# Attention in steps of two head pairs: where q and k go, how the output projection adds up, and where VectorE's jobs stand

## The chip, the cores and the metric

One core of a Trainium2 chip runs the whole kernel. The metric is the device time of one execution in microseconds (us), the median over three runs. The kernel is written engine by engine: TensorE (PE, with its weight loads PEld), VectorE (DVE), ScalarE (ACT), GpSimd (POOL) and SyncE (SP, which issues transfers) each have their own instruction stream, and semaphores order them.

## What is computed

The input is 16 sequences of 256 tokens of width 128. Each of three layers is a residual: a routed feed-forward layer with 8 experts, an attention with 16 heads of 64, and the routed layer again.

```python
x = x + 0.5 * _L0_ffn_ref(_layernorm(x), ...)
x = x + _L0_attn_ref(_layernorm(x), ...)
x = x + 0.5 * _L0_ffn_ref(_layernorm(x), ...)

q = einsum('bsd,hdk->bhsk', x, w_q); k = ...; v = ...
scores = einsum('bhqk,bhmk->bhqm', q, k) * scale
weights = softmax(scores, axis=-1)
z = einsum('bhqm,bhmk->bhqk', weights, v)
z = reshape(transpose(z)) @ w_o          # out: x + z
...
logits = tokens @ gate_weight.T          # routed layer: top-1 of 8 experts
rank = number of earlier tokens with the same expert; keep = rank < CAPACITY
out = residual + weight * expert(token)
```

## The kernel before

The first routed layer takes the first 122 us, the last experts the last 50 us. Between them stands the attention, which also computes the normalisation and the routing for the second routed layer. It works through 16 batches (one is one sequence of 256 tokens), and a batch through 8 head pairs `p`; two batches form one turn of a hardware loop. In one pair TensorE does, in this order:

- `pe_g`: q and k of the next pair into the bank `PJ`, three products of 256 columns for each (a high and a low part of the weights and of the activations, L1005 to L1007);
- the scores of this pair, four products into two banks `SC` (L1101). The two heads use different halves of the array's rows;
- `pe_v`: a quarter of V into the right half of the bank `Z` (L1035 to L1037);
- the transposes of the probabilities of two pairs ago into `PT[0]` and `PT[1]` (L1021), and between the two halves a job of the batch that also uses `PJ` (table `MIDDLE`: the transposes of the next batch's input, the output projection of the whole batch before, the routing's transposes, logits and ranks);
- probabilities times V of three pairs ago into the left half of `Z` (L1123). The heads use different halves of the array's columns.

`take` makes each user of `PJ` wait until the user before it has been read out. ScalarE copies q and k out of `PJ` (L716), computes the exponentials (L721, four of 256 columns a pair, each followed by a read of its sum), and copies V (L749), the even half of the transposed probabilities (L769) and the result z twice (L735 `zh`, L736 `zf`). VectorE takes the row maxima of the scores (L868, `nbias`), the reciprocals of the sums (L877), copies the odd half of the transposes (L902), and does the small steps of the normalisations and of the routing (`dve_var`, `route_pick`, `route_final`, `prep_x1y`). GpSimd multiplies the probabilities by the reciprocals (L639, 1024 columns), subtracts `zh` from `zf` (L625) and sends tokens to their experts' slots (L353). `X`, `V`, `probT` and the tiles named `shared` are the same memory under several names, which is why the trace calls V and the transposed probabilities X, and the probabilities shared.

Of the kernel before, what the change touches and what calls it, by code (L numbers as in the profile page):

```python
# [13 lines left out]
P = 128  # L14
# [17 lines left out]
NV = 4 * BT  # L32
# [7 lines left out]
def macaron_kernel(nc, x, w_q, w_k, w_v, w_o, gate, gamma, beta, wi, wo, ident_in, before_in, ebase_in, rev_in,  # L40
                   noslot_in, tokid_in, empty_in, out):
# [15 lines left out]
    with ctx:  # L57
# [14 lines left out]
        noslot = sb("noslot", [P, GT])  # L72
# [18 lines left out]
        class Routing:  # L91
# [3 lines left out]
            def __init__(self, f, n, ring):  # L95
                self.n, self.ring = n, ring
                small = ("mean", "diff", "m2", "var", "amul", "lmax",
                         "cmax", "rank", "base", "keep", "den", "rden", "d1", "d2", "d3")
                wide = ("dlt", "exl", "cand", "hotf", "lg", "rkp", "rk", "rsel", "bsel")
# [5 lines left out]
                self.tiles["rstd"] = [sb(f"r{f}_rstd{q}", [P, 2 * n]) for q in range(ring)]  # L105
                self.tiles["st"] = [sb(f"r{f}_st{q}", [P, n, 6]) for q in range(ring)]
                self.tiles["cadd"] = [sb(f"r{f}_cadd{q}", [P, n]) for q in range(ring)]
                self.tiles["tot"] = [sb(f"r{f}_tot{q}", [P, NE]) for q in range(ring)]
# [30 lines left out]
        c_mean, c_diff, c_m2, c_var, c_vare, c_rs, c_mul, c_add = [  # L139
            sb(f"c_{k}", [P, BT]) for k in ("mean", "diff", "m2", "var", "vare", "rs", "mul", "add")]  # L140
# [24 lines left out]
        zf = [sb(f"zf{i}", [P, SEQ]) for i in range(2)]  # L165
# [17 lines left out]
        for f in range(2):  # L183
            R.append({k: sem(f"f{f}_{k}") for k in (
                "stats", "var_ready", "rstd_ready", "tok_done", "tT_ps", "tT_ready", "logit_ps",
                "delta_ready", "exl_ready", "hot_ready", "hots", "rank_ps", "seen_done", "final", "dest_ready",
                "scattered", "first", "x_done", "stored", "logit_read", "rank_read", "aff", "id_set")})
# [7 lines left out]
        c_stats, c_rstd, c_chain = sem("c_stats"), sem("c_rstd"), sem("c_chain")  # L195
        ya_ready, x_plus_ya = sem("ya_ready"), sem("x_plus_ya")
        yT_ps, yT_hi, yT_lo = sem("yT_ps"), sem("yT_hi"), sem("yT_lo")
        qk_ps, qk_ready = sem("qk_ps"), sem("qk_ready")
# [5 lines left out]
        o_ps, oT_ready, o_back_ps, o_added = sem("o_ps"), sem("oT_ready"), sem("o_back_ps"), sem("o_added")  # L204
# [14 lines left out]
        N_VAR = 7  # L219
        N_FINAL = 11  # L220

        def dve_var(dve, stats, chain_sem, mean, diff, m2, vare, var, base):

            k = base
# [964 lines left out]
```

## Time and profile before

| | |
|---|---|
| median of 3 runs | 822.21 us (821.62 to 823.81) |
| profiled execution: its own time | 822.5 us |
| span of its instructions | 820.0 us |
| TensorE busy | 760.7 us |
| VectorE busy | 582.7 us |
| ScalarE busy | 590.3 us |
| GpSimd busy | 471.6 us |
| mean granted clock of TensorE | 0.957 |

The span runs from the first instruction to the last one; the own time holds 2.5 us more, around it. Matmuls are pipelined and their ends are modelled, so two starts say more of TensorE's pace than one duration.

### The profile page before, as it was taken

Reading aid. Unit: us, or ns where it says so; the run is one execution under the profiler, and the core shown is the slowest. Engines: PE = TensorE matmul, PEld = TensorE weight load, DVE = VectorE, ACT = ScalarE, POOL = GpSimd, SP = SyncE. Lnnn points to the kernel's source line nnn. Section 1 sums busy time; section 2 is a strip of 40 time slices with the busy share of each in tenths; the row PEclk is TensorE's granted clock in tenths of the full one; section 3 lists DMA queues with packets and bytes.
Section 4 is the critical chain, followed back from the end, with each engine's and each line's share of the span. In section 5 each row is a group of like instructions: output and inputs, shape, how many; then the busy total and the mean of one; then the engine's idle time right before and its main releaser. Section 6 shows DMA issues by size and latency. Waiting matters only on the chain.

```text
span 820.0 us, 18238 instructions
## 1 busy us (share of the span) xinstructions
PE 760.7 (93%) x5674; PEld 572.6 (70%) x5674; DVE 582.7 (71%) x1700; ACT 590.3 (72%) x1854; POOL 471.6 (58%) x397
## 2 busy tenths in 40 slices
PE   5864979999999999999999999999999999998794
PEld 3833946777777777777777777777777777776384
DVE  6751528568787787878787877877888787857362
ACT  3651318879788888887888888797978888886231
POOL 4773524655656566656565757565666566565243
PEclk8575999999999999999999999999999999999897
DMA  8951510000000000000000000000000000000130
GB/s 237 327 179 57 174 50 6 3 7 2 28 2 26 2 26 0 26 1 23 0 23 8 12 6 10 7 11 8 10 9 7 9 1 9 2 9 1 53 91 26
DMA packets 38051, 30.48 MB, mean 37 GB/s; under 512 B 4539, under 2 KB 34958, under 8 KB 37985
## 3 DMA queue, kind: packets, MB, share of 16 engines
q1 hardware_dynamic: 32448, 23.14, 9.8%
q0 software_dynamic: 4096, 5.94, 2.2%
q10 hardware_dynamic: 1440, 0.69, 0.3%
q8 instruction: 21, 0.34, 0.2%
q14 instruction: 46, 0.37, 0.1%
HBM read 15.41 MB, written 18.97 MB: 42 GB/s over the span
## 4 chain that ended last, share of the span: by engine, by line
PE 54%; issue 16%; POOL 16%; DVE 7%; DMA 3%; ACT 2%; ACTq 1%; POOLq 0%; DVEq 0%; SPq 0%
PE SC L1101 10%; PE Z L1123 9%; PE PT L1021 7%; POOL shared L639 7%; PE PJ L1005 4%; POOL zl L625 4%; POOL disp L353 3%; PE Z L1035 3%; PE PJ L1043 2%; PE PJ L1006 2%; PE PJ L1007 2%; PE PJ L1044 2%; PE PJ L1045 2%; ACT shared L721 1%; PE PJ L414 1%
## 5 line engine op out<-in xcount | busy, mean ns | idle before, releaser
L639 POOL TENSOR_TENSOR shared<-shared,rsum 128x1024 f32<-128x1024 f32 x128 | 243.0, 1898 | 232.3 <-DVE rsum L877 190.9
L721 ACT ACTIVATE shared<-SC,nbias 128x256 f32<-128x256 f32 x512 | 236.9, 473 | 0.0
L868 DVE TENSOR_REDUCE nbias<-SC 128x2 f32<-128x512 f32 x256 | 164.4, 683 | 88.9 <-PE SC L1101 88.9
L1021 PE MATMUL PT<-ident,shared 128*128 128x128 f32 x1024 | 148.0, 274 | 2.6 <-POOL shared L639 2.6
L1101 PE MATMUL SC<-QK 64*128 64x256 f32 x1024 | 145.2, 402 | 0.8 <-ACT shared L721 0.8
L1123 PE MATMUL Z<-X 128*64 128x256 f32 x1024 | 138.8, 392 | 0.2 <-ACT zf L736 0.2
L1021 PEld LDWEIGHTS PT<-ident,shared 128*128 128x128 f32 x1024 | 117.3, 142 | 3.7 <-POOL shared L639 3.7
L721 ACT ACTIVATION_READ_ACCUMULATOR shared<-SC,nbias 128x1 f32 x512 | 105.7, 206 | 0.0
L716 ACT ACTIVATE QK<-PJ 128x512 f32<-128x512 f32 x128 | 76.5, 598 | 39.7 <-PE PJ L1007 39.7
L1101 PEld LDWEIGHTS SC<-QK 64*128 64x128 f32 x1024 | 88.2, 186 | 23.3 <-issue 1.3
L625 POOL TENSOR_TENSOR zl<-zf,zh 128x256 fp32r<-128x256 f32 x128 | 93.5, 731 | 6.8 <-ACT zf L736 6.7
L1123 PEld LDWEIGHTS Z<-X 128*64 128x64 f32 x1024 | 62.2, 136 | 40.1 <-issue 21.6
L902 DVE COPY X<-PT 128x512 f32<-128x512 f32 x128 | 87.0, 680 | 1.7 <-PE PT L1021 1.7
L769 ACT ACTIVATE X<-PT 128x512 f32<-128x512 f32 x128 | 77.4, 605 | 1.7 <-PE PT L1021 1.7
L735 ACT ACTIVATE zh<-Z 128x256 fp32r<-128x256 f32 x128 | 49.3, 385 | 33.2 <-PE Z L1123 29.6
L1005 PEld LDWEIGHTS PJ<-yTh,wqh 128*128 128x128 f32 x128 | 23.8, 186 | 50.7 <-issue 25.0
L749 ACT ACTIVATE X<-Z 128x256 f32<-128x256 f32 x128 | 49.2, 384 | 7.1 <-PE Z L1037 1.5
L1035 PEld LDWEIGHTS Z<-wvh,yTh 128*128 128x128 f32 x128 | 23.8, 186 | 42.4 <-issue 42.1
L877 DVE RECIPROCAL rsum<-sums 128x4 f32<-128x4 f32 x128 | 22.6, 176 | 42.1 <-ACT shared L721 41.4
L1005 PE MATMUL PJ<-yTh,wqh 128*128 128x256 f32 x128 | 49.0, 383 | 1.9 <-DVE yTl L856 1.0
L1035 PE MATMUL Z<-wvh,yTh 128*128 128x256 f32 x128 | 49.5, 387 | 0.0
L736 ACT ACTIVATE zf<-Z 128x256 f32<-128x256 f32 x128 | 48.5, 379 | 0.0
(175 smaller groups left out, 1557.7 us busy)
## 6 DMA issues: line engine op xcount, KB each, us to landing
disp<-empty SPq DMA_DIRECT2D x8, 516.0 KB, 6.8
wqk<-disp SPq DMA_DIRECT2D x12, 258.0 KB, 2.9
X<-in_x_dram SPq DMA_DIRECT2D x4, 512.0 KB, 6.9
ewo<-in_wo_dram SPq DMA_DIRECT2D x8, 256.0 KB, 8.3
x_dram<-shared SPq DMA_DIRECT2D x4, 512.0 KB, 7.4
X<-in_wi_dram SPq DMA_DIRECT2D x8, 256.0 KB, 5.6
shared<-x_dram SPq DMA_DIRECT2D x16, 128.0 KB, 2.1
out_dram<-r_row SPq DMA_DIRECT2D x16, 128.0 KB, 1.8
```

Of the source, the lines that this page charges most:

```text
L625: nc.gpsimd.tensor_tensor(zl[:, zp, :], zf[zp % 2][:], zh[:, zp, :].bitcast(F32), ALU.subtract).then_inc(z_lo, 1)
L639: nc.gpsimd.tensor_tensor(v, v, bc(rsum[q][:], SEQ), ALU.mult).then_inc(prob_ready, 1)
L716: nc.scalar.activation(QK[p % 2][:], PJ[:], ACT.Copy).then_inc(qk_ready, 1)
L721: ins = nc.scalar.activation(prob[p % 4][:, h, c, :], SC[p % 2][h][:, c * SEQ:(c + 1) * SEQ], ACT.Exp, bias=nbias[p % 4][:, k:k + 1], accu ...
L769: nc.scalar.activation(probT[tp % 2][0].rearrange("p j q -> p (j q)"), PT[0][:], ACT.Copy).then_inc(pT_even, 1)
L868: nc.vector.tensor_reduce(nbias[p % 4][:, 2 * h:2 * h + 2], SC[p % 2][h][:].rearrange("p (c k) -> p c k", c=2), AX.X, ALU.max, negate=True ...
L902: nc.vector.tensor_copy(probT[tp % 2][1].rearrange("p j q -> p (j q)"), PT[1][:]).then_inc(pT_odd, 1)
L1005: nc.tensor.matmul(o, hi[:, pair], yTh[par][:], start=True, stop=False)
L1021: ins = nc.tensor.transpose(PT[h][:, j * SEQ + c * P:j * SEQ + (c + 1) * P], prob[tp % 4][:, h, c, j * P:(j + 1) * P], ident[:])
L1035: nc.tensor.matmul(VPS, yTh[par][:, t], wvh[:, part], start=True, stop=False)
L1101: ins = nc.tensor.matmul(SC[p % 2][h][:, c * SEQ:(c + 1) * SEQ], QK[p % 2][head, c * P:(c + 1) * P], QK[p % 2][head, SEQ:2 * SEQ], start=T ...
L1123: ins = nc.tensor.matmul(Z[DK * h:DK * h + DK, 0:SEQ], V[:, j, (2 * zp + h) * DK:(2 * zp + h + 1) * DK], probT[zp % 2][h][:, j, :], start= ...
```

## The change

A batch is now four steps `s` of two pairs. Each score bank is put to a second use once its exponentials are done: q and k of the next step's even and odd pair go into `SC[0][0]` and `SC[0][1]` (`QKPS`), V of the step into `SC[1][0]` (`VPS`), and the batch's jobs into `SC[1][1]` (`MB`, with `RIGHT`, `LOGITS`, `RANKS`). `Z` holds z of two pairs, and `PJ` holds the output projection alone, to which `pe_o` adds two pairs in each step. TensorE waits for counts of `exp_done` ahead of each use of a score bank.

The copies get wider (V, `zh` and `zf` of 512 columns instead of twice 256), VectorE copies q and k of the odd pair (`qk_odd`), ScalarE computes x + y (`x_plus_y`, until now VectorE's `prep_x1y`). The variances come from `bn_aggr` instead of arithmetic on the halves; the routing reads logits and ranks from PSUM directly and takes fewer small steps; the constant `noslot` is gone. The routing of a batch (statistics, norm, logits, pick, final) runs three pairs later than before, from step 0 to step 3 of the second batch after its own; GpSimd no longer holds back a normalisation until the routing's final step is done, but only the subtraction behind it.

```diff
@@ TensorE
+            def batch(b, par):
+                for s in range(NS):
...
+                        pe.wait_ge(qk_even, k + 1)
+                        pe.wait_ge(qk_odd, k + 1)
+                            pe.wait_ge(exp_done, 2 * g - 2)
+                        pe_scores(b, 2 * s)
+                            pe.wait_ge(v_ready, k)
+                            pe.wait_ge(exp_done, 2 * g)
+                        wait_mb_free(b)
+                        pe_scores(b, 2 * s + 1)
+                    if valid(zb):
+                        pe_z(zb, zs)
+                    if valid(nb):
+                        pe.wait_ge(exp_done, 2 * g + 1)
+                        pe_qk(nb, 2 * ns, par if ns else 1 - par)
+                        pe.wait_ge(exp_done, 2 * g + 2)
+                        pe_qk(nb, 2 * ns + 1, par if ns else 1 - par)
+                    if valid(tb):
+                        pe_transpose_probs(tb, 2 * ts)
+                    if valid(b):
+                        pe.wait_ge(exp_done, 2 * g + 3)
+                        pe_v(b, s, par)
+                        pe.wait_ge(exp_done, 2 * g + 4)
...
+                    middle(b, s, par)
+                    if valid(ob):
+                        pe_o(ob, os_)
+                    if valid(tb):
+                        pe_transpose_probs(tb, 2 * ts + 1)
@@ VectorE, step 3 of a batch
+                    if s == 3 and valid(b - 2):
+                        route_pick(dve, 1, b - 2)
+                        route_weight(dve, 1, b - 2)
+                    if valid(b):
+                        inverse_sums(b, 2 * s)
+                        inverse_sums(b, 2 * s + 1)
+                    if valid(nb):
+                        qk_copy(nb, 2 * ns + 1)
+                    if valid(tb):
+                        probT_odd(tb, 2 * ts)
...
+                    if s == 3 and valid(b - 2):
+                        read_ranks(dve, 1, b - 2, RANKS)
+                    if s == 3 and valid(b - 1):
+                        add_attention(b - 1, 1 - par)
+                    if s == 3 and valid(b - 2):
+                        route_final(dve, 1, b - 2)
+                    if valid(tb):
+                        probT_odd(tb, 2 * ts + 1)
@@ GpSimd
-                    if p == 3 and valid(b - 2):
-                        pool.wait_ge(R[1]["x_done"], b - 1)
-                        pool.wait_ge(R[1]["dest_ready"], b - 1)
-                    if valid(pb):
-                        pool.wait_ge(rsum_ready, at(pb, pp) + 1)
+                    if valid(b):
+                        normalise(b, 2 * s)
+                        normalise(b, 2 * s + 1)
+                    if s == 3 and valid(b - 2):
+                        pool.wait_ge(R[1]["x_done"], b - 1)
+                        pool.wait_ge(R[1]["dest_ready"], b - 1)
+                    if valid(zb):
+                        z_low(zb, zs)
```

TensorE's stream before, in the loop, from V of an odd pair through its transposes and z to q and k of the next pair (L1035 to L1037 are V, L1021 the transposes, L1123 is z):

```order
L1101 MATMUL SC10<-QK1 128x256
L1101 MATMUL SC11<-QK1 128x256
L1035 MATMUL Z<-wvh,yTh0 128x256 [waits z_ready]
L1036 MATMUL Z<-wvl,yTh0 128x256
L1037 MATMUL Z<-wvh,yTl0 128x256
L1016 REGISTER_ALU
L1021 MATMUL PT0<-ident,shared1 128x128 [waits pT_even,prob_ready]
L1021 MATMUL PT0<-ident,shared1 128x128 x3
L1021 MATMUL PT1<-ident,shared1 128x128 [waits pT_odd]
L1021 MATMUL PT1<-ident,shared1 128x128 x3
L1123 MATMUL Z<-X 64x256 [waits v_ready,pT_odd,pT_even]
L1123 MATMUL Z<-X 64x256 x3
```

TensorE's stream of the changed kernel, from the start of a step to its z (L1067 are the scores of both pairs, L1108 is z of the step before last):

```order
L1163 REGISTER_ALU
L1166 ISA [waits qk_odd,qk_even]
L1067 MATMUL SC00<-QK0 128x256 [waits exp_done]
L1067 MATMUL SC01<-QK0 128x256
L1067 MATMUL SC00<-QK0 128x256
L1067 MATMUL SC01<-QK0 128x256
L1067 MATMUL SC10<-QK1 128x256 [waits yT_lo,f1_tT_ready,exp_done,v_ready]
L1067 MATMUL SC11<-QK1 128x256
L1067 MATMUL SC10<-QK1 128x256
L1067 MATMUL SC11<-QK1 128x256
L1108 MATMUL Z<-X 64x256 [waits v_ready,z_ready,pT_odd,pT_even]
L1108 MATMUL Z<-X 64x256 x7
```

The scores of two pairs now stand together, and z of two pairs behind them with nothing between. The waits for the transposed halves, which stood after each pair's transposes, stand at z of the next step.

VectorE's stream before, at the end of the routing's final step (L347 `dest`), with the next batch's norm (L841) and the next pair's maxima (L868) behind it:

```order
L346 REGISTER_ALU [waits f1_id_set]
L347 TENSOR_TENSOR r1_dest0<-r1_d30,noslot 128x2 [waits f1_final]
L835 TENSOR_SCALAR c_mul<-c_rs 128x2 [waits c_rstd]
L836 SCALAR_TENSOR_TENSOR c_add<-c_rs,c_mean 128x2
L841 TENSOR_SCALAR shared3<-shared2,c_mean,c_rs 128x128 [waits yT_ps]
L841 TENSOR_SCALAR shared3<-shared2,c_mean,c_rs 128x128
L902 COPY X<-PT1 128x512 [waits z_ps,pT_ps]
L867 ISA
L868 TENSOR_REDUCE nbias0<-SC00 128x2 [waits scores_ps]
L867 REGISTER_ALU
L868 TENSOR_REDUCE nbias0<-SC01 128x2 [waits scores_ps]
```

VectorE's stream of the changed kernel, at the end of step 3 (L341 is `dest`, L910 the copy of the odd pair's transposes, L894 the maxima of the next batch's step 0):

```order
L331 TENSOR_REDUCE r1_rank0<-r1_rsel0 128x2 [waits f1_final]
L332 REGISTER_ALU
L333 TENSOR_SCALAR r1_over0<-r1_rank0 128x2 [waits f1_final]
L335 TENSOR_TENSOR r1_d10<-r1_rank0,r1_base0 128x2
L336 SCALAR_TENSOR_TENSOR r1_row0<-r1_rank0,r1_half0 128x2
L338 REGISTER_ALU
L340 REGISTER_ALU [waits f1_slot,f1_final]
L341 TENSOR_TENSOR r1_dest0<-r1_d10,r1_over0 128x2 [waits f1_id_set]
L910 COPY X<-PT1 128x512 [waits z_ps,pT_ps]
L893 ISA
L894 TENSOR_REDUCE nbias0<-SC00 128x2 [waits scores_ps]
```

The final step now ends right before the copy for which the next step's z waits, and the maxima of the next step stand behind both.

ScalarE's stream before, for one pair (L716 the copy of q and k, L721 exponentials, L749 V, L769 the even half of the transposes):

```order
L713 REGISTER_ALU
L715 ISA [waits qk_ps]
L716 ACTIVATE QK0<-PJ 128x512 [waits scores_ps]
L742 ISA
L745 REGISTER_ALU [waits bias_ready]
L721 ACTIVATE shared0,sums0<-SC00,nbias0 128x256 [waits pT_ps]
L721 ACTIVATE shared0,sums0<-SC00,nbias0 128x256
L749 ACTIVATE X<-Z 128x256 [waits v_ps]
L721 ACTIVATE shared0,sums0<-SC01,nbias0 128x256 x2
L766 REGISTER_ALU
L769 ACTIVATE X<-PT0 128x512 [waits z_ps,pT_ps]
```

ScalarE's stream of the changed kernel, the last three quarters of a step's exponentials (L728) and the copy of q and k behind them (L718):

```order
L728 ACTIVATE shared0,sums0<-SC01,nbias0 128x256 [waits pT_ps,bias_ready]
L728 ACTIVATE shared0,sums0<-SC01,nbias0 128x256
L722 ISA
L725 REGISTER_ALU [waits bias_ready]
L728 ACTIVATE shared0,sums1<-SC10,nbias1 128x256 [waits pT_ps]
L728 ACTIVATE shared0,sums1<-SC10,nbias1 128x256
L722 REGISTER_ALU
L728 ACTIVATE shared0,sums1<-SC11,nbias1 128x256 [waits pT_ps,bias_ready]
L728 ACTIVATE shared0,sums1<-SC11,nbias1 128x256
L715 REGISTER_ALU
L717 ISA [waits qk_ps]
L718 ACTIVATE QK0<-SC00 128x512 [waits scores_ps]
```

The copy of q and k, which stood ahead of a pair's exponentials, now stands behind all eight exponentials of a step.

## Rows read from the trace of the kernel before

**Rows 1.** The page: busy time by engine, then the granted clock in 40 slices.
```profile
PE 760.7 (93%) x5674; PEld 572.6 (70%) x5674; DVE 582.7 (71%) x1700; ACT 590.3 (72%) x1854; POOL 471.6 (58%) x397
...
PEclk8575999999999999999999999999999999999897
```

**Rows 2.** Windows: PE, PEld, DVE, ACT, POOL busy (instructions), clock, DMA share, GB/s.
```profile
154.00:714.00 560.00, 558.02 (x4265) 417.03 (x4265) 445.68 (x1201) 472.32 (x1548) 342.55 (x281) 1.00 0.03 10
```

**Rows 3.** Timeline of TensorE (start us, us): four scores groups L1101.
```profile
121.51 0.70 PE L1101 MATMUL SC<-QK 64*128 64x256 f32 x4
...
193.02 1.13 PE L1101 MATMUL SC<-QK 64*128 64x256 f32 x8
...
710.08 1.13 PE L1101 MATMUL SC<-QK 64*128 64x256 f32 x8
...
743.63 0.70 PE L1101 MATMUL SC<-QK 64*128 64x256 f32 x4
```

**Rows 4.** Timeline of TensorE: one pair from q and k to q and k.
```profile
316.29 0.39 PE L1005 MATMUL PJ<-yTh,wqh 128*128 128x256 f32 x1
316.51 0.28 PE L1006 MATMUL PJ<-yTh,wql 128*128 128x256 f32 x1
...
317.19 1.13 PE L1101 MATMUL SC<-QK 64*128 64x256 f32 x8
318.26 0.39 PE L1035 MATMUL Z<-wvh,yTh 128*128 128x256 f32 x1
...
318.71 1.04 PE L1021 MATMUL PT<-ident,shared 128*128 128x128 f32 x8
319.68 1.08 PE L1123 MATMUL Z<-X 128*64 128x256 f32 x8
320.70 0.39 PE L1005 MATMUL PJ<-yTh,wqh 128*128 128x256 f32 x1
```

**Rows 5.** Timeline of TensorE: first product of an output projection, transposes behind it.
```profile
328.43 0.38 PE L1043 MATMUL PJ<-zh,woh 128*128 128x256 f32 x1
...
331.36 0.60 PE L1021 MATMUL PT<-ident,shared 128*128 128x128 f32 x4
```

**Rows 6.** Timeline: scores, maxima, exponentials; from the page two copies of 512.
```profile
312.39 1.13 PE L1101 MATMUL SC<-QK 64*128 64x256 f32 x8
...
313.55 1.29 DVE L868 TENSOR_REDUCE nbias<-SC 128x2 f32<-128x512 f32 x2 [2.03 <-PE SC L1101]
...
319.20 0.47 ACT L721 ACTIVATE shared<-SC,nbias 128x256 f32<-128x256 f32 x1
...
319.64 0.47 ACT L721 ACTIVATE shared<-SC,nbias 128x256 f32<-128x256 f32 x1
...
L716 ACT ACTIVATE QK<-PJ 128x512 f32<-128x512 f32 x128 | 76.5, 598 | 39.7 <-PE PJ L1007 39.7
L902 DVE COPY X<-PT 128x512 f32<-128x512 f32 x128 | 87.0, 680 | 1.7 <-PE PT L1021 1.7
```

**Rows 7.** Timeline of GpSimd and VectorE: a small instruction beside a normalisation.
```profile
306.61 1.90 POOL L639 TENSOR_TENSOR shared<-shared,rsum 128x1024 f32<-128x1024 f32 x1 [0.33 <-DVE rsum L877]
...
307.03 1.49 DVE L272 TENSOR_SCALAR r_amul<-r_rstd 128x2 f32<-128x2 f32 x1
```

**Rows 8.** Timeline of VectorE and GpSimd: end of a routing, normalisation behind it.
```profile
329.74 0.17 DVE L331 TENSOR_TENSOR r_rsel<-r_rk,r_hotf 128x16 f32<-128x16 f32 x1
...
330.81 0.16 DVE L347 TENSOR_TENSOR r_dest<-r_d,noslot 128x2 int32<-128x2 f32 x1
331.19 1.93 POOL L639 TENSOR_TENSOR shared<-shared,rsum 128x1024 f32<-128x1024 f32 x1 [2.89 <-DVE r_dest L347]
```

**Rows 9.** Timeline of VectorE behind the last batch.
```profile
761.98 0.49 DVE L244 BATCH_NORM_STATS2 r_st<-shared 128x6 f32<-128x128 f32 x2
...
764.83 0.60 DVE L279 TENSOR_SCALAR r_row<-shared,r_mean,r_rstd 128x128 f32<-128x128 f32 x2
...
770.89 0.16 DVE L347 TENSOR_TENSOR r_dest<-r_d,noslot 128x2 int32<-128x2 f32 x1
```

More of the change, by code:

```diff
@@ L96, in __init__ @@
                 self.n, self.ring = n, ring
[L97 to L99 removed]
+                small = ("amul", "lmax",
+                         "cmax", "rank", "base", "over", "den", "rden", "half", "d1")
+                wide = ("dlt", "exl", "cand", "rk", "rsel", "bsel")
                 self.tiles = {k: [sb(f"r{f}_{k}{q}", [P, n]) for q in range(ring)] for k in small}
@@ L323, in route_final, with read_ranks @@
+        def read_ranks(dve, f, i, ranks):
+            r, s, n = rt[f], R[f], rt[f].n
+            fin, b = s["final"], i * N_FINAL
+            dve.wait_ge(s["rank_ps"], i + 1)
             if is_first(i):
@@ new lines, in pe_v @@
+            def pe_v(b, s, par):
+                part = slice(s * SEQ, (s + 1) * SEQ)
+                for j in range(BT):
+                    t = slice(j * P, (j + 1) * P)
+                    o = VPS[:, j * SEQ:(j + 1) * SEQ]
+                    nc.tensor.matmul(o, yTh[par][:, t], wvh[:, part], start=True, stop=False)
+                    nc.tensor.matmul(o, yTh[par][:, t], wvl[:, part], start=False, stop=False)
+                    ins = nc.tensor.matmul(o, yTl[par][:, t], wvh[:, part], start=False, stop=True)
+                ins.then_inc(v_ps, 1)
@@ new lines, in pe_z @@
+            def pe_z(b, s):
+                k = step_of(b, s)
+                pe.wait_ge(pT_even, at(b, 2 * s) + 2)
+                pe.wait_ge(pT_odd, at(b, 2 * s) + 2)
+                pe.wait_ge(v_ready, k + 1)
+                if not is_step0(b, s):
+                    pe.wait_ge(z_ready, k)
+                for i in range(2):
+                    p = 2 * s + i
+                    for j in range(2):
+                        for h in range(2):
+                            ins = nc.tensor.matmul(
+                                Z[DK * h:DK * h + DK, i * SEQ:(i + 1) * SEQ],
+                                V[:, j, (2 * p + h) * DK:(2 * p + h + 1) * DK],
+                                probT[i][h][:, j, :], start=j == 0, stop=j == 1)
+                ins.then_inc(z_ps, 1)
@@ new lines, in pe_o @@
+            def pe_o(b, s):
+                k = step_of(b, s)
+                pe.wait_ge(z_lo, k + 1)
+                if s == 0 and not is_first(b):
+                    pe.wait_ge(oT_ready, b)
+                for p in (2 * s, 2 * s + 1):
+                    nc.tensor.matmul(OPS, woh[:, p, :], zh[:, p, :], start=p == 0, stop=False)
+                    nc.tensor.matmul(OPS, wol[:, p, :], zh[:, p, :], start=False, stop=False)
+                    ins = nc.tensor.matmul(OPS, woh[:, p, :], zl[:, p, :], start=False, stop=p == NPAIR - 1)
+                ins.then_inc(o_part, 1)
```

650 lines of the change are left out of this document (308 added, 342 removed).

## The prediction, made before the changed kernel was run

> **What bounds the kernel now.** First the page: TensorE is busy for 760.7 of 820.0 us, and the granted clock is at its upper level (2.4 GHz, a 9 in every slice) through the whole attention [rows 1]. Then the windows: from 154 to 714 us TensorE is busy for 558.02 of 560 us, ScalarE for 472, VectorE for 446, GpSimd for 343 [rows 2]. Such a 99.7% could still hide waits, since ends are modelled, so the starts decide. The scores groups of 193.02 and 710.08 lie 13 batches apart: 39.77 us a batch [rows 3]. Inside a pair [rows 4], starts follow one another without a hole: q and k take 0.90, scores 1.07, V 0.45, transposes 0.97, z 1.02, together 4.41 us. A batch is 8 x 4.41 = 35.3, the output projection 2.93 [rows 5], and 1.6 for the small jobs and their edges. So TensorE's own stream sets the batch, and nobody else does. Only that stream's length, or a wait put into it, can move the attention.
>
> **What TensorE's stream contains besides products.** In [rows 5] 24 products of 256 columns take 2.93 us. The first start-to-start in a q and k group is 0.22 [rows 4], and (2.93 - 0.22) / 23 = 0.118 is what one product costs. So the first one pays 0.10 more. Six products are 0.81, but scores start after 0.90: 0.09 more where the shape of the array's use changes (128 rows to 64). Scores and z are four products whose two heads run side by side, 8 records each; I take 0.84 for their streaming (0.21 for each of four passes), which leaves 0.23 of edges in 1.07 and 0.18 in 1.02. Behind V the transposes start without an edge: 318.71 - 318.26 = 0.45 = 0.22 + 2 x 0.118. Edges therefore come where whole-array work meets half-array work, four times a pair, eight times in two pairs. Waits and register instructions that stand at V-to-transposes cost nothing there.
>
> **The new step, without stalls.** Two pairs: scores 1.07 + 0.84 = 1.91; z 1.02 + 0.84 = 1.86; q and k 0.81 + 0.70 = 1.51; transposes 0.87 (0.97 less the edge); V, now six products in a whole-array run, 0.70; two pairs of output projection 0.70; transposes 0.97. Sum 8.52 us, against 2 x 4.41 + 2.93 / 4 = 9.55 before. The gain of 1.03 is five edges fewer. Four steps are 34.1. The batch's jobs (input transposes, routing transposes, logits, ranks, transposes of the projection) remain; I take 1.2 of today's 1.6: **35.3 a batch** if nothing stalls. The place that no row shows is z right behind scores. I count both edges there; if a change from halves by row to halves by column cost nothing, a step would be 0.15 shorter, 10 us in 64 steps. The Trainium skill ("TensorEngine Tiling (Array Packing)", Key Properties) says that a change of tiling mode drains TensorE; by it the edge stays and the sum with it.
>
> **Do the others keep up in a plain step?** Time from the step's first score. Maxima start at 1.16 and come every 0.61 (two in 1.29, one 0.68) [rows 6]: done at 1.85, 2.45, 3.1, 3.7. Exponentials start at 1.91, 0.45 apart [rows 6]; eight end at 5.5. The copy of q and k (0.60) is done at 6.1, `zh`, even transposes, V and `zf` follow at about 0.49 each. VectorE inverts the sums at 5.8 and has copied q and k of the odd pair (0.68) at 6.6. The next scores are due at 8.5, so both copies are hidden with 1.9 to spare, and so are the new count waits: the third exponential pair is done at 4.8, V is due at 6.1. This slack is the cover for the exponentials now standing in one block; if a step were under 6.2 they would set it.
>
> **Where it stalls: step 3.** After its maxima (3.7) VectorE does pick and weight, but the sum over experts waits for an exponential that ScalarE does behind the copy of q and k (6.3). So the reciprocals come at 7.1 to 7.3, the copy of q and k ends at 7.9, and that of the first odd transposes at 8.5, for which the second transposes wait: 0.3 us lost, the step takes 9.2. GpSimd normalises 1.90 each [rows 7] from 7.3 to 9.2 and from 9.2 to 11.1. VectorE meanwhile reads the ranks, adds the attention (done 9.3) and starts `route_final`. In [rows 7] a small instruction of VectorE lasts 1.49 because it starts 1.48 before a normalisation ends; undisturbed such ones take 0.16 [rows 8]. Before, GpSimd waited for `dest` with its normalisation (2.89 idle) [rows 8], so from L331 to the end of L347 took 1.23. Now nothing holds it back, and one of the small instructions stands until 11.1; `dest` is done at about 12.0 and the copy of the odd transposes behind it at 12.7. The Trainium skill ("SBUF — State Buffer", Who interferes with whom) says that a VectorE instruction with two SBUF inputs contends with GpSimd's reads and a reduction never does; the trace agrees in L272's 1.49 us, which falls under its two-port rule.
>
> **Step 0.** It starts at 9.2 of the step before, so these two jobs end at 3.6 in its own time. z needs that copy: TensorE stands from 1.9 to 3.7. The maxima start at 3.6 in place of 1.16, and statistics of two batches (two in 0.49 [rows 9], four 0.85) stand between the pairs' maxima, so the odd exponentials run from 6.5 to 8.3. ScalarE then copies q and k, `zh` and the even transposes until 9.9, for which the second transposes wait from 9.4. With the odd half behind them the step ends at about 10.9 or 11.0: 2.4 over 8.52. `bn_aggr` has no row; between the small ones' 0.16 and the statistics' 0.28 [rows 9] I take 0.2, and it moves the stall by under 0.3.
>
> A batch: 34.1 + 1.2 + 0.3 + 2.4 = **38.0**, 1.8 less than 39.8.
>
> **The sum.** Fourteen batches from the third on: 14 x -1.8 = -25.2. First two: 71.5 now (121.51 to 193.02) [rows 3]; without earlier pairs' work steps take 6.7, 7.6, 7.8, 8.5, then 8.6, 8.8, 8.6, 8.8, sum 65.4: -6.1. Edges: step 0 of the third batch has no routing before it (-1.8), and the last scores now stand 8.2 before their batch's end instead of 6.3 (-1.8, rounded). Tail: today the last `dest` ends at 771.05, 27.4 behind the last scores [rows 3, 9]. Now z of the last step starts only at 18.2 of the last step's clock (a step late, and two pairs behind GpSimd), its low part is ready at 23.3, the projection's transposes at 25.3; then the routing of the 15th batch ends (27.3), scatters (29.7), and only then GpSimd raises the last batch's power (30.8), whose token rows wait for that scatter (31.5). From there to `dest` 6.06 before [rows 9], 5.6 now: 37.1, less 0.95 for the odd scores, 36.2: +8.8. Head: one constant less to load, -0.5. Total -25.2 - 6.1 - 3.6 + 8.8 - 0.5 = -26.6. From the profiled execution's 822.5 that is 795.9; it stands 0.3 above the median of 822.21, so **795.6 us**.
>
> **Rivals.** (a) *No hold.* If `route_final` gets through beside GpSimd, `dest` ends near 10.5, z waits 0.1 and step 0 takes 9.3: 36.3 a batch, -1.7 x 14 = -24 more: **772**. For it: no row shows the final step's instructions beside two normalisations, and one that starts just as the first ends may slip in. Against: L272's row.
> (b) *A second hold.* If two small ones each wait for a normalisation of their own, 1.9 more a batch: 795.6 + 27 = **822**, no change. Against: the second normalisation is the last before GpSimd waits for `dest`.
> (c) *Slower: waits stop the weight loads.* A step has six places where like work meets like behind count waits (scores-scores, q-q, q-transposes, transposes-V, V-projection, projection-transposes), with up to four waits at the second scores. If each paid the 0.10 of a first product, 0.6 x 64 = 38: **834**. It decides from 26.6 / 64 = 0.42 a step. Against: V-to-transposes carries two waits and a register instruction today and pays nothing.
> (d) *The step does not shorten at all*, since a loop through the copies binds it: it would need a copy later than 8.5, and 6.6 is what I find.
>
> **Chances and range.** Forecast (a batch of 37 to 39; 782 to 808) 0.48; (a) 0.27; between forecast and (b), 808 to 819, 0.11; (b) 0.04; (c) and (d) 0.10. A difference under 0.3% (2.5 us) can't be told from none. Faster 0.86, same 0.04, slower 0.10. The range reaches from (a) less 4 for what the unseen edge gives, 768, to 813, half way into the stalls of (b).
>
> **What would show it.** Scores groups 8.5 apart in a plain step, 9.2 from step 3 to step 0, and 10.9 behind it; 38.0 a batch. Right: first q and k product to z's shape with 0.09 edges only where the shape changes; a VectorE instruction of `route_final` of 1 to 2 us ending with a normalisation; z of step 0 waiting for VectorE's copy. Wrong: TensorE pauses inside scores or between like groups (c), or no long small one (a). The sum fails first if the hold of step 3 is mis-sized, since it carries 2.4 x 14 = 34 us.

## The result, and the profile of the changed kernel

| | before | after |
|---|---|---|
| median | 822.0 us (821.62 to 823.81, 4 runs) | 793.49 us (793.43 to 795.91, 4 runs) |
| profiled execution, span | 820.0 us | 791.4 us |
| a batch, scores to scores | 39.77 us (mean of 13) | 37.98 us (mean of 12, from the fourth on) |

The ratio is 0.9656 (95% interval 0.9633 to 0.9679): 28.5 us faster. The forecast was 795.6. The page of after, beside [rows 1] (busy time by engine, granted clock in 40 slices, then three of the costliest groups with the idle time ahead of them):

```profile
PE 705.6 (89%) x5674; PEld 579.5 (73%) x5674; DVE 501.7 (63%) x1512; ACT 531.8 (67%) x1630; POOL 459.8 (58%) x333
...
PEclk9575999999999999999999999999999999999897
...
L1108 PE MATMUL Z<-X 128*64 128x256 f32 x1024 | 125.1, 386 | 22.0 <-DVE X L910 10.8
L1082 PE MATMUL PT<-ident,shared 128*128 128x128 f32 x1024 | 136.0, 275 | 5.4 <-ACT X L738 5.3
L1067 PE MATMUL SC<-QK 64*128 64x256 f32 x1024 | 127.9, 389 | 2.1 <-DVE QK L889 1.8
```

TensorE runs the same 5674 products and is busy for 55 us less. Inside the attention it now waits, nearly all of it ahead of z and of the transposes. A plain step in the timeline of TensorE in after (L1058 begins q and k, L1092 V, L1121 the projection):

```profile
440.12 2.00 PE L1067 MATMUL SC<-QK 64*128 64x256 f32 x16
442.04 1.95 PE L1108 MATMUL Z<-X 128*64 128x256 f32 x16
443.92 0.38 PE L1058 MATMUL SC<-yTh,wqh 128*128 128x256 f32 x1
...
445.45 1.04 PE L1082 MATMUL PT<-ident,shared 128*128 128x128 f32 x8
446.24 0.36 PE L1092 MATMUL SC<-wvh,yTh 128*128 128x256 f32 x1
...
447.35 0.37 PE L1121 MATMUL PJ<-zh,woh 128*128 128x256 f32 x1
...
448.15 1.20 PE L1082 MATMUL PT<-ident,shared 128*128 128x128 f32 x8
449.28 2.00 PE L1067 MATMUL SC<-QK 64*128 64x256 f32 x16
```

Scores 1.92, z 1.88, q and k 1.53: two pairs' worth without a hole, where [rows 4] has a change of shape on either side of each. The next step is the one that stalls. GpSimd and VectorE there, in the timeline of after:

```profile
447.28 3.74 POOL L620 TENSOR_TENSOR shared<-shared,rsum 128x1024 f32<-128x1024 f32 x2 [6.66 <-DVE rsum L903]
...
448.76 0.17 DVE L323 TENSOR_TENSOR r_seen<-SC,r_seen 128x8 f32<-128x8 f32 x1
448.84 0.42 DVE L916 TENSOR_TENSOR shared<-SC,shared 128x256 f32<-128x256 f32 x1
449.18 1.88 DVE L329 TENSOR_TENSOR r_rsel<-r_rk,r_hot 128x16 f32<-128x16 f32 x1
...
451.71 0.16 DVE L341 TENSOR_TENSOR r_dest<-r_d,r_over 128x2 int32<-128x2 f32 x1
451.82 0.69 DVE L910 COPY X<-PT 128x512 f32<-128x512 f32 x1
452.43 1.28 DVE L894 TENSOR_REDUCE nbias<-SC 128x2 f32<-128x512 f32 x2
```

And TensorE in the same step:

```profile
452.61 1.95 PE L1108 MATMUL Z<-X 128*64 128x256 f32 x16 [1.33 <-issue]
...
459.02 1.06 PE L1082 MATMUL PT<-ident,shared 128*128 128x128 f32 x8 [0.54 <-ACT X L738]
460.01 2.00 PE L1067 MATMUL SC<-QK 64*128 64x256 f32 x16
```

`r_rsel`, a VectorE multiplication of 128 by 16 elements that takes 0.17 elsewhere, stands for 1.88 us (I call that the hold): it starts as the second of the two normalisations starts (half of 3.74 behind 447.28, at 449.15) and ends with it (451.02). `dest` and the copy of the odd transposes follow, and TensorE, done with its scores at 451.2, begins z at 452.61. This step takes 10.73 us. The hold stands ahead of z in step 0 of every batch from the fourth to the 15th (1.88 or 1.89 us), and z then waits 1.33 to 1.48 us.

### The profile page after: what moved, and what is told of

Same layout as the page of the kernel before. It is cut to its first block and busy times, and to the rows that moved or that the text cites. A ratio compares the mean times of both kernels' runs of the same rounds, so it can differ in the third digit from the quotient of the medians.

```text
span 791.4 us, 18074 instructions
## 1 busy us (share of the span) xinstructions
PE 705.6 (89%) x5674; PEld 579.5 (73%) x5674; DVE 501.7 (63%) x1512; ACT 531.8 (67%) x1630; POOL 459.8 (58%) x333
## 5 line engine op out<-in xcount | busy, mean ns | idle before, releaser
L728 ACT ACTIVATE shared<-SC,nbias 128x256 f32<-128x256 f32 x512 | 234.6, 481 | 115.6 <-DVE nbias L894 115.6
L894 DVE TENSOR_REDUCE nbias<-SC 128x2 f32<-128x512 f32 x256 | 160.3, 683 | 23.3 <-PE SC L1067 20.6
L1108 PE MATMUL Z<-X 128*64 128x256 f32 x1024 | 125.1, 386 | 22.0 <-DVE X L910 10.8
L1067 PE MATMUL SC<-QK 64*128 64x256 f32 x1024 | 127.9, 389 | 2.1 <-DVE QK L889 1.8
L1108 PEld LDWEIGHTS Z<-X 128*64 128x64 f32 x1024 | 70.1, 137 | 69.4 <-issue 42.6
L910 DVE COPY X<-PT 128x512 f32<-128x512 f32 x128 | 87.9, 687 | 50.3 <-PE PT L1082 50.2
L1067 PEld LDWEIGHTS SC<-QK 64*128 64x128 f32 x1024 | 94.1, 186 | 21.3 <-issue 12.1
L728 ACT ACTIVATION_READ_ACCUMULATOR shared<-SC,nbias 128x1 f32 x512 | 109.2, 213 | 0.0
L625 POOL TENSOR_TENSOR zl<-zf,zh 128x512 fp32r<-128x512 f32 x64 | 81.2, 1268 | 27.9 <-DVE r_dest L341 12.9
L748 ACT ACTIVATE zh<-Z 128x512 fp32r<-128x512 f32 x64 | 40.8, 637 | 8.5 <-PE Z L1108 8.5
L889 DVE COPY QK<-SC 128x512 f32<-128x512 f32 x64 | 44.0, 688 | 3.5 <-PE SC L1060 1.8
L1058 PE MATMUL SC<-yTh,wqh 128*128 128x256 f32 x128 | 43.0, 336 | 2.8 <-ACT shared L728 1.9
L1058 PEld LDWEIGHTS SC<-yTh,wqh 128*128 128x128 f32 x128 | 24.1, 188 | 27.6 <-issue 20.4
L248 POOL TENSOR_TENSOR r_rstd<-r_vars,mhalf 128x4 f32<-128x4 f32 (+1 forms) x20 | 28.3, 1417 | 26.2 <-DVE r_vars L241 26.2
L348 POOL DMA_INDIRECT disp<-r_row,r_dest x32 | 32.4, 1014 | 18.9 <-DVE r_dest L341 11.6
L1092 PE MATMUL SC<-wvh,yTh 128*128 128x256 f32 x128 | 41.4, 323 | 0.0
```

The lines of the kernel that those rows point to most:

```text
L625: nc.gpsimd.tensor_tensor(zl[:, both, :].rearrange("p a q -> p (a q)"), zf[s % 2][:], zh[:, both, :].rearrange("p a q -> p (a q)").bitcast ...
L728: ins = nc.scalar.activation(prob[p % 4][:, h, c, :], SC[p % 2][h][:, c * SEQ:(c + 1) * SEQ], ACT.Exp, bias=nbias[p % 4][:, k:k + 1], accu ...
L889: nc.vector.tensor_copy(QK[1][:], QKPS[1][:]).then_inc(qk_odd, 1)
L894: nc.vector.tensor_reduce(nbias[p % 4][:, 2 * h:2 * h + 2], SC[p % 2][h][:].rearrange("p (c k) -> p c k", c=2), AX.X, ALU.max, negate=True ...
L910: nc.vector.tensor_copy(probT[p % 2][1].rearrange("p j q -> p (j q)"), PT[1][:]).then_inc(pT_odd, 1)
L1058: nc.tensor.matmul(o, hi[:, pair], yTh[par][:], start=True, stop=False)
```

## The experiments

The kernel before gave 823.9 us beside e1 to e4, 823.85 beside e5 to e8 and 822.54 beside e10, for 822.0 beside the changed kernel. Medians of different sessions can so differ by 2 us for one and the same kernel, and the steps are the finer measure. They are read from scores group to scores group; the table behind the experiments has them.

**e1: the wait for `dest` between the two normalisations.**

```diff
                         normalise(b, 2 * s)
-                        normalise(b, 2 * s + 1)
                     if s == 3 and valid(b - 2):
...
                         pool.wait_ge(R[1]["dest_ready"], b - 1)
+                    if valid(b):
+                        normalise(b, 2 * s + 1)
```

> GpSimd waits for the routing's final step ahead of the second normalisation of step 3, so no normalisation runs beside that final step. Theory (the hold of one small VectorE instruction by the second normalisation makes step 0 long): the 1.88 us instruction falls to about 0.17, dest is done 1.7 us earlier, z of step 0 no longer waits for VectorE's copy, step 0 falls from 10.7 to 9.2 to 9.5 us, a batch from 38.0 to 36.6, the time by 14 x 1.4 = 20 us to about 774. Rival (step 0 is long because four statistics stand between its maxima, and the hold only fills a wait): the small instruction gets short as well, but step 0 stays above 10.4 and the time within 3 us of 793.5. Second rival (the later second normalisation is waited for by its transposes a step later): step 0 or 1 gets longer, and the time is over 793.5.

Measured: 770.8 us, ratio 0.9359 (0.9334 to 0.9384). Step 0 is 8.9 to 9.0. The timeline of e1 at the same place:

```profile
439.85 0.17 DVE L329 TENSOR_TENSOR r_rsel<-r_rk,r_hot 128x16 f32<-128x16 f32 x1
439.95 2.00 PE L1068 MATMUL SC<-QK 64*128 64x256 f32 x16
440.68 0.16 DVE L341 TENSOR_TENSOR r_dest<-r_d,r_over 128x2 int32<-128x2 f32 x1
440.78 0.69 DVE L911 COPY X<-PT 128x512 f32<-128x512 f32 x1
441.06 1.89 POOL L620 TENSOR_TENSOR shared<-shared,rsum 128x1024 f32<-128x1024 f32 x1 [1.22 <-DVE r_dest L341]
441.88 1.95 PE L1109 MATMUL Z<-X 128*64 128x256 f32 x16
```

With GpSimd idle for 1.22 us the instruction that stood for 1.88 takes 0.17, and z starts 1.93 behind its scores. The hold is what most of the stall is made of: a batch takes 36.3 us for 38.0, and of the 2.0 us that step 0 had over the 8.60 of e7 below, 0.3 to 0.4 are left. GpSimd pays with a wait, and nobody waits for GpSimd there.

**e2: the final step behind VectorE's copy.**

```diff
-                    if s == 3 and valid(b - 2):
-                        route_final(dve, 1, b - 2)
                     if valid(tb):
                         probT_odd(tb, 2 * ts + 1)
+                    if s == 3 and valid(b - 2):
+                        route_final(dve, 1, b - 2)
```

> VectorE's route_final stands behind the copy of the odd transposes instead of ahead of it, ahead of the maxima all the same. The hold stays. Theory (step 0 loses by two ways, z that waits for the copy and the maxima and exponentials that start late; the later one ends last): z of step 0 no longer waits, the maxima start at about 2.9 instead of 3.2 us of step 0, and since the second transposes wait for ScalarE's copy behind the late exponentials, step 0 only falls from 10.7 to about 10.3 us; 14 x 0.35 = 5 us less, about 788. Rival (the wait of z alone sets step 0): step 0 falls to about 9.3 and the time to about 774, as without the hold.

Measured: 788.69 us, ratio 0.957 (0.9551 to 0.9589). z no longer waits (it starts 1.93 us behind its scores), yet step 0 still takes 10.15 to 10.5: the maxima stand behind the held final step, and with them the exponentials. In the same batch as above they start 2.55 us into the step, where after has 3.15; the hold is 1.05 us now, since `r_rsel` starts later and still ends with the normalisation. Freeing z alone gives back only 4.8 us.

**e4: the statistics behind the third maximum.**

```diff
                         maxima(b, 2 * s)
+                        maxima(b, 2 * s + 1, (0,))
...
-                        maxima(b, 2 * s + 1)
+                        maxima(b, 2 * s + 1, (1,))
```

> In step 0 the four statistics stand behind the third maximum instead of ahead of it. Theory: the odd exponentials of step 0 start when the even ones end, 0.45 us earlier, and since they set when ScalarE copies the even transposes, step 0 falls by 0.4 us: 14 x 0.4 = 5.6 us less, about 788. Rival (z's wait for VectorE's copy sets step 0, the exponentials only follow it): no change, within 1 us of 793.5.

Measured: 790.25 us, ratio 0.9583 (0.9562 to 0.9604); step 0 10.24 and 10.34. The statistics of two batches stood on the path to the odd pair's exponentials and cost 0.4 a batch there. The medians are only 3.2 us apart, but from the first scores to the last the attention is 4.9 us shorter (580.87 for 585.77); the rest lies outside it, where nothing was changed.

**e5: the softmax weight, which waits for ScalarE, behind the ranks.**

```diff
                         route_pick(dve, 1, b - 2)
-                        route_weight(dve, 1, b - 2)
...
                         route_delta(dve, 1, b - 2, LOGITS)
+                    if s == 3 and valid(b - 2):
+                        route_weight(dve, 1, b - 2)
```

> In step 3 route_weight, which waits for an exponential of ScalarE, stands behind the reciprocals and the two copies instead of ahead of them; GpSimd is as in the changed kernel. Theory: the reciprocals of step 3 come at 4 and 5.8 us instead of 7.1, so both normalisations are over by about 8.3 us and the final step behind them is not held; the second transposes of step 3 no longer wait (9.2 to 9.0 us), the final step ends near 10.8 instead of 12.0, step 0 falls from 10.7 to about 9.8; together 1.1 us a batch, 15 us less, about 778. Rival (the hold moves with the list, since the weight's own small instructions now stand beside the normalisations): no small instruction less than 1 us long, step 0 above 10.4, the time within 4 us of 793.5.

Measured: 775.19 us, ratio 0.9418 (0.9399 to 0.9437), a batch 36.46. Step 3 lost its stall (9.0), and step 0 gained more than expected (9.36 instead of 9.8). In the timeline of e5:

```profile
435.69 3.75 POOL L620 TENSOR_TENSOR shared<-shared,rsum 128x1024 f32<-128x1024 f32 x2 [3.81 <-DVE rsum L903]
...
438.55 0.91 DVE L301 TENSOR_TENSOR r_bsel<-r_hot,ebase 128x16 f32<-128x16 bf16 x1
...
440.59 0.17 DVE L329 TENSOR_TENSOR r_rsel<-r_rk,r_hot 128x16 f32<-128x16 f32 x1
```

The reciprocals no longer stand behind the exponential, so both normalisations are over (439.44) when the final step begins. Another product of two SBUF tiles meets their end and loses only 0.74. One wait of 2.00 us, which by itself costs TensorE 0.2, had moved GpSimd's work onto the final step.

**e3: z of two pairs split by q and k.** `pe_z` computes one pair at a call; the second call stands behind `pe_qk` of the odd pair.

```diff
-                        pe_z(zb, zs)
+                        pe_z(zb, zs, 0)
...
                         pe_qk(nb, 2 * ns + 1, par if ns else 1 - par)
+                    if valid(zb):
+                        pe_z(zb, zs, 1)
```

> The same products, but z of the even pair stands behind the scores and z of the odd pair behind q and k, so a step has five changes of the array's shape instead of three. Theory (the new step is shorter because five of eight edges of 0.2 us are gone): 0.4 us more in each step in which TensorE sets the pace, plain steps from 9.05 to 9.45 us, step 0 partly hidden in its stall, in all 20 to 25 us more, about 815. Rival (the gain came from waits that are gone or from the shorter lists of the other engines, and edges are cheap once loads are ahead): plain steps stay within 0.1 of 9.05, the time within 5 us of 793.5.

Measured: 820.93 us, ratio 0.9954 (0.9939 to 0.9969); plain steps 9.65 for 9.05, step 0 unchanged. So a step pays 0.60, not 0.40. TensorE in e3, and the end of the second and of the fourth exponential, the reads of their sums:

```profile
457.01 1.08 PE L1109 MATMUL Z<-X 128*64 128x256 f32 x8
457.87 0.20 ACT L728 ACTIVATION_READ_ACCUMULATOR shared<-SC,nbias 128x1 f32 x1
458.13 0.39 PE L1058 MATMUL SC<-yTh,wqh 128*128 128x256 f32 x1
...
458.77 0.21 ACT L728 ACTIVATION_READ_ACCUMULATOR shared<-SC,nbias 128x1 f32 x1
458.82 0.28 PE L1060 MATMUL SC<-yTl,wkh 128*128 128x256 f32 x1
459.04 0.39 PE L1058 MATMUL SC<-yTh,wqh 128*128 128x256 f32 x1
459.26 0.28 PE L1059 MATMUL SC<-yTh,wql 128*128 128x256 f32 x1
...
459.94 1.08 PE L1109 MATMUL Z<-X 128*64 128x256 f32 x8
460.96 1.10 PE L1082 MATMUL PT<-ident,shared 128*128 128x128 f32 x8
```

Half of z now leads to q and k after 1.12 instead of 1.02, and q of the odd pair comes 0.22 behind the last product of the even one and itself takes 0.22 to the next, where 0.12 is the rule: 0.3 more in all, where two further changes of shape have no part. Both groups wait for the exponentials of their bank. The even one begins 0.06 behind the end of the second read (458.07), the odd one 0.06 behind that of the fourth (458.98). The same 0.05 to 0.06 stand in each of eighteen steps of e3 (those from 151.74 to 256.9 and from 445.43 to 515.1), also in step 0, where both ends come 1.5 us later. So TensorE follows ScalarE there, since it comes half a z earlier in its step than in after. That wait, with the slower start behind it, is 0.3 of the 0.60, and 0.3 is left for two changes of shape where I had 0.40. e3 alone is therefore a poor price for one; e10 has it without this wait.

**e8: nine more waits in each step, all satisfied long before.** Three each at the odd q and k, at V and at the odd transposes.

```diff
+            def idle_waits():
+                for sem_, n in ((wqk_lo, 2), (wv_lo, 1), (wo_lo, 1)):
+                    pe.wait_ge(sem_, n)
...
+                        idle_waits()
                         pe_qk(nb, 2 * ns + 1, par if ns else 1 - par)
```

> Three waits for semaphores that were satisfied long ago are added ahead of three groups that follow work of the same shape (q and k of the odd pair, V, the second transposes), 9 a step. Theory: TensorE's queue is ahead of the array, and what waits cost is hidden up to one product's length (0.12 us), so three in a row of some 0.06 us each show in part: 0.1 to 0.2 us a group, 0.3 to 0.5 a step, 20 to 30 us, about 818. Rival one (waits are free): within 2 us of 793.5. Rival two (a wait stops the loading of weights whenever it stands there, as the third rival of the prediction had it, and the changed kernel pays it already): no further cost beyond the instructions' own time, since the edge is there in both.

Measured: 794.63 us, ratio 0.9645 (0.9627 to 0.9663), steps of 9.05 and 9.06 as in after. The expectation that waits cost something fell, and no row shows the 0.06 us for one wait that it took. All nine stand where a wait stood before, so e8 alone can't say what the first wait at such a place costs; after's plain step can. Between q and k of the even and the odd pair there is such a wait, and the whole group takes 1.53, where a first product of 0.22 and eleven of 0.118 make 1.52. The two together refute rival (c) of the prediction.

**e6: the kernel before, with V and the transposes ahead of the scores.** A pair of TensorE is written in another order, to bring like shapes together.

```diff
                     if valid(b):
+                        pe_v(b, par, p)
+                    pe_transpose_probs(b, p, 0)
+                    if p in MIDDLE:
+                        middle(b, par, p)
+                    pe_transpose_probs(b, p, 1)
+                    if valid(b):
                         g = at(b, p)
```

> The kernel before the change, with one thing moved: V and the transposes stand ahead of the scores, so TensorE's order in a pair is q and k, V, transposes, scores, z. The same products and waits, no wider copy, the same banks. Theory (edges between whole-array and half-array work cost 0.2 us each): three changes of shape a pair instead of four, pairs of 4.41 become 4.2, 0.2 x 128 = 26 us less than before, about 797 where before is 822. Rival (the changed kernel won by its wider copies, its freed banks and the shorter lists of the other engines, the edges are how the records are modelled): pairs stay at 4.41 and the time within 4 us of before, or longer since the maxima come 1.4 us later in the pair.

Measured: 1047.59 us, ratio 1.271 (1.2683 to 1.2737), a plain miss. From the page of e6:

```profile
L639 POOL TENSOR_TENSOR shared<-shared,rsum 128x1024 f32<-128x1024 f32 x128 | 242.8, 1896 | 457.0 <-DVE rsum L877 346.1
L868 DVE TENSOR_REDUCE nbias<-SC 128x2 f32<-128x512 f32 x256 | 165.0, 686 | 354.8 <-PE SC L1107 354.8
L1021 PE MATMUL PT<-ident,shared 128*128 128x128 f32 x1024 | 167.5, 296 | 125.3 <-POOL shared L639 123.7
```

As I read these waits, the order closed a loop over four engines: scores, maxima, reciprocals behind them in VectorE's list, normalisation, transposes, and only then the next scores. Each waits for the next one, and the edges can't be read in it. An order of TensorE can't be tried alone when the other engines' lists were written for the old one.

**e7: e1, e4 and e5 together**, the three diffs above in one kernel.

> Three edits at once on the changed kernel: GpSimd waits for the final step ahead of the second normalisation of step 3, the statistics of step 0 stand behind the third maximum, the routing's weight behind the copies of step 3. Theory: nothing but TensorE's stream is left, so step 3 falls from 9.2 to 9.0 and step 0 to about 8.75; a batch of 35.9 us against 36.3 with the first edit alone, 5 us less than that run. Rival (the other two edits only ever mattered beside the hold): the same time as the first edit alone within 1.5 us.

Measured: 762.67 us (762.05 to 763.64), ratio 0.9262 (0.9246 to 0.9277). Every batch takes 35.71, the steps 8.60, 9.05, 9.06, 9.00. The window of e7 over the 13 batches (us, then busy time of PE, PEld, DVE, ACT, POOL, clock, DMA share, GB/s):

```profile
185.00:650.00 465.00, 465.00 (x3947) 388.81 (x3947) 334.53 (x989) 388.42 (x1249) 304.09 (x205) 1.00 0.04 11
```

TensorE is busy for 465.00 of 465.00 us; in after it was 496.98 of 520. This beats both kernels, and its batch is what the changed order gives without stalls. The three moves alone give 22.7, 3.2 and 18.3 us, all three in one kernel 30.8: e1 and e5 take the same hold away.

**e10: e7 with the projection between scores and z.**

```diff
+                    if valid(ob):
+                        pe_o(ob, os_)
                     if valid(zb):
                         pe_z(zb, zs)
...
-                    if valid(ob):
-                        pe_o(ob, os_)
```

> This is the version with all three moves (step 3's wait ahead of the second normalisation, the statistics behind the third maximum, the weight late), a batch of 35.7 us with nothing left but TensorE's own stream. The output projection of two pairs (six products of 256 columns, whole array) is moved from behind V to between the scores and z. The number of products is unchanged; the shape of the array's use now changes once more within a step (halves of the rows, whole array, halves of the columns, where before the halves met). By the theory of edges, leaving one shape costs 0.09 and entering another 0.10: plain steps go from 9.05 to 9.24 us. The low part of z from step 3 is ready only some 4.6 us into step 0, later than the new place (1.9 us), so step 0 also waits for GpSimd's subtraction, by about 2.7 us; whatever of it the other work does not take up goes on top. Sum: 3 x 0.19 + 0.19 + 2.7 = 3.5 a batch, 39.2 us, and in all 762.7 + 14 x 3.5 + 2 x 0.8 = about 813 us. The rival, that a change from halves of the rows straight to halves of the columns already costs two edges, so that whole-array work between them adds nothing: plain steps stay at 9.05 and the total is about 803. The steps of plain kind decide, not the total.

Measured: 834.7 us, ratio 1.0151 (1.0134 to 1.0167). The steps say what was asked: steps 1 to 3 take 9.23, 9.29 and 9.21 for 9.05, 9.06 and 9.00, so about 0.20 for one change of shape more, and the rival's 9.05 is out. The total is 22 us over the expectation, and that is a find of its own. Step 0 takes 12.97, not 11.5. TensorE in the timeline of e10:

```profile
467.14 2.00 PE L1070 MATMUL SC<-QK 64*128 64x256 f32 x16
471.62 0.38 PE L1124 MATMUL PJ<-zh,woh 128*128 128x256 f32 x1 [2.49 <-POOL zl L625]
...
472.52 3.59 PE L1111 MATMUL Z<-X 128*64 128x256 f32 x16
476.04 0.39 PE L1061 MATMUL SC<-yTh,wqh 128*128 128x256 f32 x1
```

And windows of e10 over the same place (columns as in e7's):

```profile
471.60:472.50 0.90, 0.88 (x6) 0.77 (x6) 0.85 (x3) 0.90 (x5) 0.76 (x1) 0.99 0.00 0
472.50:474.00 1.50, 1.50 (x9) 0.91 (x10) 1.02 (x7) 0.88 (x4) 1.20 (x2) 0.50 0.10 34
474.00:475.50 1.50, 1.50 (x10) 0.80 (x8) 0.00 (x0) 0.00 (x0) 1.49 (x3) 0.50 0.09 31
475.50:476.00 0.50, 0.50 (x4) 0.00 (x0) 0.00 (x0) 0.00 (x0) 0.50 (x2) 0.61 0.00 0
476.00:480.00 4.00, 4.00 (x36) 3.91 (x34) 1.38 (x2) 2.30 (x5) 3.51 (x2) 1.00 0.00 0
```

The wait of 2.49 is the expectation's 2.7. Behind it, z takes 3.52 to the next start instead of 1.88: the granted clock is at its lower level (0.50, 1.2 GHz) for nearly the whole of z. 8.60 + 0.20 + 2.49 + 1.64 = 12.93. From the fourth batch on each batch makes this wait (2.49, in the last one 2.33). In 11 of the 13 the clock falls, at a moment between the end of the wait and 1.6 us behind it, stays low for 3.4 us, and step 0 takes 12.80 to 13.01. In the other two it stays at 1.00, and step 0 takes 11.35 and 11.37, which is 8.60 + 0.20 + 2.49 = 11.29. So the wait and the clock are two prices: the wait is paid each time, the clock in 11 of 13, and 11 x 1.64 = 18 of the 22 us are the clock's. In after, the waits of 1.33 to 1.48 never lowered it, nor did a wait of 1.20 in e10's third batch: no step 0 of after is above 10.74.

| us, from scores to scores, batches 4 to 14 | step 3 | step 0 | steps 1, 2 | a batch |
|---|---|---|---|---|
| after | 9.16 to 9.38 | 10.54 to 10.74 | 9.05 | 38.0 |
| e1 | 9.16 to 9.29 | 8.91 to 9.04 | 9.05 | 36.3 |
| e2 | 9.16 to 9.40 | 10.15 to 10.50 | 9.05 | 37.65 |
| e4 | 9.16 to 9.29 | 10.22 to 10.35 | 9.05 | 37.6 |
| e5 | 9.00 | 9.34 to 9.37 | 9.05 | 36.46 |
| e7 | 9.00 | 8.60 | 9.05 | 35.71 |
| e3 | 9.60 | 10.75 | 9.65 | 39.65 |
| e8 | 9.17 to 9.34 | 10.60 to 10.75 | 9.05 | 38.0 |
| e10 | 9.20 | 12.90 to 13.01, twice 11.36 | 9.26 | 40.7, twice 39.45 |

What the early wait of GpSimd for `dest` [rows 8] is worth in the kernel before was not tried.

## Why the prediction was right, and which of its terms were not

- **TensorE's stream bounds.** Right for before, and for after outside the stall. e7 shows it from the other side: with the stalls gone TensorE has no idle time, and 35.71 is left.
- **Edges.** Right in place and size. 0.10 for the first product and 0.09 for leaving make 0.19; e10 measures 0.20. The 0.3 that e3 leaves for two changes is somewhat less, as one of the two now leads to transposes of 128 columns. The open place, z straight behind the scores, carries both: scores 1.92 and z 1.88, as added up, so the 0.15 a step that a free change would have given is not there. e10 agrees: z takes the same 1.88 behind the scores and behind the whole-array projection. The Trainium skill ("TensorEngine Tiling (Array Packing)", Key Properties) says that a change of tiling mode drains TensorE. These runs show what a change costs, 0.20 us, and not what happens in it.
- **A plain step.** Mis-sized a little. I had 8.52 without jobs and 1.2 for the jobs of a batch, 35.3; e7 gives 4 x 8.61 = 34.4 and 1.27, 35.71. Of the 0.09 a step most is 0.01 to 0.02 each in scores, z, q and k, and the even transposes with V (1.59 for 1.57).
- **Step 3.** Right in kind: `r_den` waits for ScalarE's exponential for 2.00 us. It lost 0.16 to 0.38 over the 9.00 of e7, I had 0.3.
- **The hold.** Right, with instruction and length: one of 1 to 2 us that ends with a normalisation. e1 takes it away and the batch falls by 1.7, the price of rival (a), whose 772 stands beside e1's 770.8. Rival (b) is out: one hold only in each batch, since the final step's other instructions come when GpSimd has stopped. The Trainium skill ("SBUF — State Buffer", Who interferes with whom) says that a VectorE instruction with two SBUF inputs contends with a GpSimd instruction that reads SBUF, and one with at most one SBUF input does not, outside the modes that use both ports. This trace agrees: beside the same normalisations `r_seen` and the addition of the attention, each with one input in PSUM, pass in 0.17 and 0.42, and `r_rsel`, with two in SBUF, stands for 1.88. A single SBUF input is no protection by itself: L272 in before [rows 7] stood for 1.49, and in step 0 of the last batch after has a hold on such an instruction too. There `r_rsel` began just ahead of the second normalisation (676.84) and took 0.17, and the instruction two behind it stood until that normalisation was over (678.82):

```profile
677.24 1.60 DVE L333 TENSOR_SCALAR r_over<-r_rank 128x2 f32<-128x2 f32 x1
```

- **Step 0.** 10.54 to 10.74 where I had 10.9 to 11.0: 2.0 over the plain one, not 2.4. Each event came somewhat early: VectorE's copy ends 3.2 us into the step (I had 3.6), and the second transposes start at 9.7 (9.9). That offsets the plain step. The batch is 38.0 as forecast out of 0.4 too little stream and 0.4 too much stall, and that these two cancel is luck. e2, e4 and e5 show that the chain is as told (z, then the maxima behind the hold, the statistics between them), and that no part of it alone gives back more than its share.
- **First two batches.** 66.2 from the first scores (119.00) to the third batch (185.16), where the sum had 65.4. The second batch's four steps came as listed (8.62, 8.83, 8.61, 8.84). The miss of 0.8 is nearly all in the first batch: 7.73, 8.24 and 8.61 where I had 7.6, 7.8 and 8.5, so 0.4 of it is its third step.
- **Last batch.** Missed: its step 0 takes 9.90 and not 10.7 (z waits 1.02), and the batch ahead of it 37.66. That is most of the 1.25 us by which the third line of the table below is over the forecast.
- **Tail.** From the last pair's scores (705.72) to the last `dest` 36.6 us against 27.4 before; I had 36.2. In after, the timeline behind the last batch (L248 is the power whose rows wait, L341 `dest`):

```profile
734.15 0.97 POOL L348 DMA_INDIRECT disp<-r_row,r_dest  x1 [0.30 <-issue]
735.14 1.05 POOL L248 TENSOR_TENSOR r_rstd<-r_vars,mhalf 128x4 f32<-128x4 f32 x1
736.22 0.17 DVE L260 TENSOR_SCALAR r_amul<-r_rstd 128x2 f32<-128x2 f32 x1 [3.18 <-POOL r_rstd L248]
...
742.12 0.16 DVE L341 TENSOR_TENSOR r_dest<-r_d,r_over 128x2 int32<-128x2 f32 x1
```

  The order is as told: the scatters of the batch before, then the power, then the rows.
- **Head.** Mis-sized: the first scores stand at 119.00, 2.5 earlier than [rows 3]; I had 0.5. The first scatter of after starts 1.0 earlier, and the statistics that begin the attention, behind the routed layer, start 2.1 earlier (112.38 for 114.46). From there to the variance with its constant added it takes 0.97 for 1.35, as two of `bn_aggr` replace six small instructions. The sum had put both at nothing, though the change names fewer small steps and `bn_aggr`. The first scores of the variants, which leave this part alone, stand between 118.35 and 119.94, so a spread of 1.6 us lies in any such difference.

The profiled executions' own times, 822.5 and 793.51, take the sum apart:

| part | forecast | measured |
|---|---|---|
| head, to the first scores | -0.5 | -2.5 |
| first two batches | -6.1 | -5.35 |
| third batch to the last pair's scores | -25.2 - 3.6 | -30.05 |
| from there to the last `dest` | +8.8 | +9.15 |
| last `dest` to the end | 0 | -0.2 |
| sum | -26.6 | -28.95 |

The errors partly cancel, so the total is closer than its terms are. The upper end of the range, 813, is called half way into the stalls of (b); half of its 27 us above 795.6 is 809, and 813 is nearly two thirds.

## What to carry to other kernels

Count on TensorE's stream how often the shape of its use changes, and put like work together: here 0.20 us each time, and eight became three in two pairs. When an engine's wait is moved, look at what runs beside the work that it used to hold back: one early wait of GpSimd had kept the routing's final step free of holds, and moving it cost 1.7 us a batch. Before had holds too, of 1.49 (L272), 1.13 to 1.24 (L296) and 0.95 us (L225) in each batch, and they cost nothing, since TensorE did not wait for VectorE there. A hold is priced by who waits behind it. An engine whose wait looks idle may be what keeps the critical engine unheld. And an order with slack is cheap to repair: three moves of a few lines made 793.5 into 762.7.

## What the runs showed of the hardware

- Satisfied waits cost TensorE nothing: nine more in each step, the same steps (e8), and 1.53 for q and k with a wait inside. Where the wait ended only as TensorE came (e3), the product behind it took 0.22 to the next instead of 0.12.
- Behind waits of 2.33 to 2.49 us TensorE's granted clock fell to 1.2 GHz for 3.4 us in 11 of 13 cases (e10); waits of 1.20 (e10) and of 1.33 to 1.48 (after) never did it. Such a pause then costs 1.6 us more than its length, which I had not put into the expectation of e10.
- A small VectorE instruction can stand for the whole rest of a GpSimd normalisation: 1.88 for 0.17 us (`r_rsel`, two SBUF inputs), 1.60 and 1.49 (one SBUF input).
- `bn_aggr` takes 0.24 us for two, where I had 0.2 for each.
